# Local-attention scores in four quarters of the TensorE array, with an unpadded key tile

### Which function is being tuned?

```
q, k, v = to_heads(q), to_heads(k), to_heads(v)      # 8 heads of 64
q = l2norm(q) * qs ; k = l2norm(k) * ksc
q, k = rotary_xpos(q, k)
# windows of 64 tokens; each sees itself and the window before it (zeros before the first)
bq = q.reshape(b, h, w, 64, d) * 8
bk, bv = look_around(bk), look_around(bv)            # 128 keys per window
sim  = einsum('bhwid,bhwjd->bhwij', bq, bk)          # 64 queries x 128 keys x 64 features
sim  = where(mask, -max, sim)
out  = einsum('bhwij,bhwjd->bhwid', softmax(sim), bv)
x = x + out @ wo ; then token shift, layer norm, gated feed-forward, x = x + ...
```

### What does the change do?

The key tile `kZ`, with a zero-padded copy per head, becomes `kN` with one copy per pair: both heads in their own 64 partitions. VectorE writes it with one product over 128 partitions instead of two over 64. The scores of a head now contract over its own 64 partitions: rows 0 to 63 or 64 to 127 of the array, and as before columns 0 to 63 or 64 to 127 by window, so four quarters are used. The head of rows 0 to 63 writes the first bank of the region, the other head the second. With that the heads stand in S, `nmax`, `pT` and the sums in the order 0, 2, 4, 6, 1, 3, 5, 7 (`slot_of`), and the reads of the query norms and of `pT` are permuted to match. GpSimd clears only the 64 leading tokens of `kN`.

```diff
@@ -301,7 +301,7 @@
     sq = sb("sq", [P, 2, L])
     root, rnorm = sb("root", [P, 2, PAIRS, TILES, 2]), sb("rnorm", [P, 2, PAIRS, TILES, 2])
     pa, pb = sb("pa", [P, 2, L]), sb("pb", [P, 2, L])
-    ab, qT, kZ = sb("ab", [P, PAIRS, L]), sb("qT", [P, PAIRS, L]), sb("kZ", [P, PAIRS, 2, WIN + L])
+    ab, qT, kN = sb("ab", [P, PAIRS, L]), sb("qT", [P, PAIRS, L]), sb("kN", [P, PAIRS, WIN + L])
     v = sb("v", [P, NW_T, TILES, INNER])
     S = sb("S", [P, TILES, HEADS, SLOTS])
     nmax, nbias = sb("nmax", [P, TILES, HEADS]), sb("nbias", [P, TILES, HEADS])
@@ -327,6 +327,9 @@
     def spread(c):
 
         return (k.Wb, rW) if c % 2 == 0 else (k.Ub, rU)
+
+    def slot_of(h):
+        return PAIRS * (h % 2) + h // 2
 
     def half(par):
 
@@ -410,11 +413,12 @@
             def scores(l, i):
                 reg, r = pair(i)
                 r.start(pe, f"s{l}.{i}", a.masked_ready, TILES * l + i + 1)
-                for h in range(HEADS):
+                for c in range(PAIRS):
                     for w in range(NW_T):
                         t0 = i * P + w * WIN
-                        last = mm(reg[64 * w:64 * w + 64, h // 4, (h % 4) * P:(h % 4 + 1) * P],
-                                  qT[:, h // 2, t0:t0 + WIN], kZ[:, h // 2, h % 2, t0:t0 + SLOTS], start=True, stop=True)
+                        for par in range(2):
+                            last = mm(reg[64 * w:64 * w + 64, par, c * P:(c + 1) * P],
+                                      qT[half(par), c, t0:t0 + WIN], kN[half(par), c, t0:t0 + SLOTS], start=True, stop=True)
                 last.then_inc(r.full, 1)
 
             def prob_T(l, i):
@@ -430,7 +434,7 @@
                 for h in range(HEADS):
                     for w in range(NW_T):
                         last = mm(k.Wb[64 * (h % 2):64 * (h % 2) + 64, (h // 2) * P + w * WIN:(h // 2) * P + (w + 1) * WIN],
-                                  v[:, w, i, h * DH:(h + 1) * DH], pT[:, i % 2, h, w * WIN:(w + 1) * WIN],
+                                  v[:, w, i, h * DH:(h + 1) * DH], pT[:, i % 2, slot_of(h), w * WIN:(w + 1) * WIN],
                                   start=True, stop=True)
                 last.then_inc(rW.full, 1)
 
@@ -515,8 +519,7 @@
             for par in range(2):
                 nc.gpsimd.memset(kiZ[half(1 - par), par, :], 0.0)
             for par in range(2):
-                nc.gpsimd.memset(kZ[half(1 - par), :, par, :], 0.0)
-                last = nc.gpsimd.memset(kZ[half(par), :, par, 0:WIN], 0.0)
+                last = nc.gpsimd.memset(kN[half(1 - par), :, 0:WIN], 0.0)
             last.then_inc(a.zeroed, 1)
             pool.wait_ge(a.zeroed, 1)
             nc.gpsimd.tensor_copy(k.x_in[:, :, :], k.x_next[:, :, :]).then_inc(a.x_kept, 1)
@@ -577,7 +580,7 @@
                 act.wait_ge(a.nbias_ready, TILES * l + i + 1)
                 for h in range(HEADS):
                     last = op(S[:, i, h, :], S[:, i, h, :], ACT.Exp, bias=nbias[:, i, h:h + 1],
-                              scale=rnorm[:, Q, h // 2, i, h % 2:h % 2 + 1], accum_out=rsum[:, i, h:h + 1])
+                              scale=rnorm[:, Q, h % PAIRS, i, h // PAIRS:h // PAIRS + 1], accum_out=rsum[:, i, h:h + 1])
                 last.then_inc(a.prob_ready, 1)
 
             def copy_v(l, i):
@@ -720,8 +723,7 @@
                 dve.wait_ge(a.ab_ready, 8 * l + c + 1)
                 reg, r = spread(c)
                 dve.wait_ge(r.full, r.nth(f"rk{l}.{c}"))
-                link(ve.tensor_tensor(kZ[half(0), c, 0, WIN:], ab[half(0), c, :], reg[half(0), :], ALU.mult))
-                ve.tensor_tensor(kZ[half(1), c, 1, WIN:], ab[half(1), c, :], reg[half(1), :], ALU.mult).then_inc(a.k_ready, 1)
+                ve.tensor_tensor(kN[:, c, WIN:], ab[:, c, :], reg, ALU.mult).then_inc(a.k_ready, 1)
 
             def mask_max(l, i):
                 reg, r = pair(i)
@@ -732,8 +734,8 @@
                 dve.wait_ge(a.masked_ready, TILES * l + i + 1)
                 ve.tensor_reduce(nmax[:, i, :], S[:, i, :, :], AX.X, ALU.max, negate=True).then_inc(a.max_ready, 1)
                 dve.wait_ge(a.max_ready, TILES * l + i + 1)
-                ve.tensor_tensor(nbias[:, i, :].rearrange("p (c e) -> p c e", e=2),
-                                 nmax[:, i, :].rearrange("p (c e) -> p c e", e=2), rnorm[:, Q, :, i, :],
+                ve.tensor_tensor(nbias[:, i, :].rearrange("p (e c) -> p e c", e=2),
+                                 nmax[:, i, :].rearrange("p (e c) -> p e c", e=2), rnorm[:, Q, :, i, :].rearrange("p c e -> p e c"),
                                  ALU.mult).then_inc(a.nbias_ready, 1)
 
             def recips(l, i):
```

### Where does the old version spend its time?

How to read it: one execution, slowest core, us unless ns; L and a number is a source line. 1 busy time by engine, 2 the same in 40 slices (tenths; PEclk the granted TensorE clock), 3 DMA queues, 4 the chain that set the end, 5 groups by cost and what they waited for, 6 DMA issues and landing times. The chain is left out here.

```text
span 1633.7 us, 22979 instructions
## 1 busy us (share of the span) xinstructions
PE 1154.4 (71%) x8816; PEld 755.5 (46%) x8816; DVE 992.6 (61%) x1835; ACT 623.1 (38%) x1381; POOL 251.6 (15%) x172
## 2 busy tenths in 40 slices
PE   2777876578497777569749687756856868684785
PEld 2454542456255354146526445325643545532563
DVE  2575856676356574767527567386842948637773
ACT  0352445233225354524322525543332442553332
POOL 0320302001122131101012122120001302111000
PEclk9998975789689898579959889857977989866897
DMA  5000001553000000165200000026410000005530
GB/s 212 1 1 1 1 1 52 94 78 48 5 1 1 1 1 15 39 110 77 32 5 1 1 0 2 14 71 98 72 19 4 1 1 1 1 14 106 90 55 10
DMA packets 231276, 54.51 MB, mean 33 GB/s; under 512 B 220048, under 2 KB 230800, under 8 KB 230800
## 3 DMA queue, kind: packets, MB, share of 16 engines
q1 hardware_dynamic: 231152, 52.86, 17.8%
HBM read 45.37 MB, written 7.47 MB: 32 GB/s over the span
## 5 line engine op out<-in xcount | busy, mean ns | idle before, releaser
L1129 PE MATMUL PS<-onehot,CX 128*96 128x512 bf16 x320 | 91.9, 422 | 93.5 <-DVE onehot L1358 90.6
L1381 DVE TENSOR_REDUCE xnT<-PS 32x64 f32<-32x192 f32 x256 | 90.8, 355 | 69.2 <-ACT V L1307 65.6
L579 ACT ACTIVATE S<-S,nbias,rnorm 128x128 f32<-128x128 f32 x256 | 122.3, 479 | 25.8 <-DVE nbias L735 25.8
L1299 ACT ACTIVATE KC<-PS 96x1024 bf16<-96x1024 f32 x64 | 65.1, 1018 | 126.2 <-PE PS L1129 126.2
L1358 DVE TENSOR_SCALAR onehot<-idxb,consts 128x1024 bf16<-128x1024 f16 x160 | 77.6, 537 | 52.9 <-DMA idxb<-idx_scratch 48.7
L566 ACT ACTIVATE sq<-PS 128x512 f32<-128x512 f32 x64 | 38.2, 597 | 178.1 <-PE PS L376 178.1
L1135 PEld LDWEIGHTS PS<-onehot,XR 128*96 128x96 bf16 x1280 | 87.5, 134 | 25.6 <-DVE KR L1364 16.1
L1129 PEld LDWEIGHTS PS<-onehot,CX 128*96 128x96 bf16 x320 | 36.9, 132 | 126.6 <-DVE onehot L1358 101.5
L700 DVE SCALAR_TENSOR_TENSOR pb<-PS,wts,consts 128x512 f32<-128x512 f32 x64 | 48.0, 750 | 77.0 <-PE PS L376 75.1
L1135 PE MATMUL PS<-onehot,XR 128*96 128x128 bf16 x1280 | 92.1, 232 | 3.2 <-DVE KR L1364 2.9
L1364 DVE CAST KR<-PS 96x1024 bf16<-96x1024 f32 x64 | 78.1, 1220 | 26.7 <-PE PS L1135 25.7
(11 more groups left out here) (218 smaller groups left out, 2649.9 us busy)
## 6 DMA issues: line engine op xcount, KB each, us to landing
idxb<-idx_scratch SPq DMA_DIRECT2D x64, 256.0 KB, 4.9
q3c<-q_scratch SPq DMA_DIRECT2D x96, 96.0 KB, 3.0
q3r<-q_scratch SPq DMA_DIRECT2D x96, 96.0 KB, 3.8
q_scratch<-q3s SPq DMA_DIRECT2D x16, 384.0 KB, 2.5
wts<-weights_dram SPq DMA_DIRECT2D x1, 4825.5 KB, 20.6
consts<-consts_dram SPq DMA_DIRECT2D x1, 2612.5 KB, 9.0
x_next<-x_dram SPq DMA_DIRECT2D x5, 256.0 KB, 6.5
out<-soft_kr SPq DMA_DIRECT2D x16, 64.0 KB, 1.7
```

Of the source, the lines that this page charges most:

```text
L579: last = op(S[:, i, h, :], S[:, i, h, :], ACT.Exp, bias=nbias[:, i, h:h + 1], scale=rnorm[:, Q, h // 2, i, h % 2:h % 2 + 1], accum_out=rsu ...
L1129: last = mm(k.Z[0:96, e, :], k.CX[:, j, :], onehot[:, n % 2, j, e * 512:(e + 1) * 512], start=(j == 0), stop=(j == i))
L1299: op(KC[:, i % 2, :, :].rearrange("p t (g r) -> p t g r", g=GR)[:, :, :, q * RB:(q + 1) * RB], k.Z[0:96, :, :].rearrange("p a (r g t) -> p ...
L1381: last = ve.tensor_reduce(SN[32 * g:32 * g + 32, :, 8 * o:8 * o + 8].rearrange("p h t -> p t h"), part, AX.X, ALU.add)
```

### How long did it take before?

| | us |
|---|---|
| median of 3 runs (1638.55 to 1643.65) | 1639.14 |
| the profiled execution | 1635.37 |
| its span, first to last instruction | 1633.7 |
| TensorE busy, 8816 matmuls | 1154.4 (71% of the span) |
| VectorE busy | 992.6 (61%) |
| ScalarE busy | 623.1 (38%) |
| GpSimd busy | 251.6 (15%) |
| scores, line 416: 1024 passes, 275 ns mean | 61.2 |
| key products, lines 723 and 724, 32 each | 21.7 and 22.1 |
| clearing of `kZ`, lines 518 and 519, 8 each | 16.6 and 2.8 |
| mean granted TensorE clock | 0.828 of full |

### What was predicted before the run?

The prediction saw TensorE and VectorE late in turn around the score stage, then VectorE and ScalarE as the bound. Its terms, 6.3 + 7.0 + nothing for the rest = 13.3 us, gave 1626 us from the 1639.14 median; range 1610 to 1642.

### Faster or slower?

Run time went down by 1.3%.

| | before | after |
|---|---|---|
| median, range, runs, side by side | 1638.85 (1630.84 to 1643.65, 4 runs) | 1616.9 (1613.84 to 1621.96, 4 runs) |
| ratio of the two, 95% interval | | 0.9874 [0.9827, 0.9921] |
| profiled execution, its span | 1635.37, 1633.7 | 1617.48, 1615.9 |
| mean granted TensorE clock | 0.828 | 0.819 |

The kernel is 1.3% faster, some 22 us against the 13.3 forecast. The time lies in the forecast's own range, but two terms of the sum moved: one gain was priced at nothing, and one loss came that the forecast did not expect.

A forecast was written before the change was run, and what follows sets the result against it.

The forecast's parts named there:

- What bounds the stage: Score stage: TensorE late ahead of it, VectorE at the hand-over, TensorE until the first mask, then VectorE and ScalarE.
- Part one: Key product before the scores: one instead of two halves removes TensorE's idle time ahead of the scores, 6.3 us.
- rival (d): Start of the score stage: something unseen sets it, so the change does not reach the end; 1639 us, chance 0.07.
- Part two: Scores in quarters: four passes at a time save 0.87 us per tile; tile 0 alone counts, eight times, 7.0 us.
- (a): Scores: row halves don't overlap, two passes still take 0.107 us, the quarters gain zero; 1633 us, chance 0.20.
- (c): Scores: the quarters take turns, 3.4 us a tile; 1678 us, chance 0.03.
- VectorE's wait for the scores: Score stages, a sign: 12.6 us before, about the same or less in each though the stage starts 0.9 to 2.0 earlier.
- Part three: The rest: GpSimd's smaller clears cost nothing, their one wait being covered by the query projection; at most 3.4 us, once.
- still a full clock in the stage: Score stage, a sign expected in the profile after: TensorE's granted clock stays at full there.
- the time between the first mask and the first transposes grows: Score stage, a sign that the forecast is wrong, if this time increases in the profile after.
- rival (b): Score stage: less TensorE work lets the clock fall inside it, before tile 2's scores; 34 us price, 1660, chance 0.08.

The follow-up runs named there:

- e1: The changed kernel with only the key product back in two halves of 64 partitions; 1624.81 us, ratio 0.9926 to the kernel before.
- e3: The changed kernel with two GpSimd clears of the old size put back, into a part of S nobody needs then; 1621.7 us, ratio 0.9909 to the kernel before.
- e7: The kernel before the change, with one GpSimd wait more so its large clears follow VectorE's four scalings; 1631.93 us, ratio 0.9984 to the kernel before.
- e5: The changed kernel with scores contracting over all 128 rows instead of quarters, output not the reference's; 1612.39 us, ratio 0.9874 to the kernel before.
- e4: The changed kernel with scores of tile 2 computed three times and of tile 3 twice, same result; 1600.06 us, ratio 0.9789 to the kernel before.
- e2: The changed kernel with all heads of rows 0 to 63 issued first, then rows 64 to 127; 1623.39 us, ratio 0.9927 to the kernel before.
- e6: The kernel with repeated scores (tile 2 three times, tile 3 twice) plus seven unread matmuls per stage; 1594.14 us, ratio 0.9764 to the kernel before.

### Why was the prediction right, and where it was not?

**What bounds the stage** was read rightly: TensorE late ahead of the scores, VectorE at the hand-over, then the masks. e1 brings the idle time back by the key product alone.

**Part one**, 6.3 us: measured 6.3. All eight stages start right behind the values, so rival (d) falls, and the 32 key products take 22.0 us, by this row of the groups of the kernel after (after the bar: busy us, mean ns of one; then idle time before them and what ended it):

```profile
L726 DVE TENSOR_TENSOR kN<-ab,PS 128x512 f32<-128x512 f32 x32 | 22.0, 687 | 8.9 <-PE PS L401 5.3 <-POOL qT L531 3.1
```

**Part two**, 0.87 us a tile and 7.0 in all: measured (1.98 - 1.10) = 0.88 for 32 passes and 6.7 on the path, so it is four at a time and rivals (a) and (c) fall. The rule of the Trainium skill (TensorE: Matmul & The Clock Gate, Part 3), matmuls strictly in program order, would have given two passes in 0.107 us by the prediction's working; here four go in 0.110, and the measurement decides. VectorE's wait for the scores stayed the same though the stage starts earlier, as expected (who waited for the scores in the kernel after: us, times):

```profile
  DVE S L731: 12.9, 8
```

**Part three**, the clears at nothing, **is the step that failed**. The prediction asked only who *waits* for them, found ScalarE's copy, and saw that covered. It did not ask what runs *beside* them. Three of the four batches lost 2 us of VectorE there, 6.0 us in all, on the way to TensorE's first work of the batch; e3 brings them back and e7 takes them away in the kernel before. The number stood in the profile before, in its group of scalings, first row; the second fence is the same group after:

```profile
L652 DVE TENSOR_SCALAR pT<-x_next,mv,rstd 128x128 f32<-128x128 f32 x16 | 10.8, 833 | 0.1
```

```profile
L655 DVE TENSOR_SCALAR pT<-x_next,mv,rstd 128x128 f32<-128x128 f32 x16 | 4.8, 384 | 0.1
```

A scaling of 128 columns that takes 0.83 us on the mean, where one in the quiet takes 0.34, asks for its reason. The Trainium skill (SBUF — State Buffer, section "Who interferes with whom") has one: VectorE's operations of one tensor with scalars can take the port pair that it shares with GpSimd, and the second to come then waits for the whole of the other's instruction. The rows agree in the length, 2.19 us of one scaling beside a clear of 2.08 and 2.21 beside one of 2.01; they don't show the order, since the scaling's record starts 0.02 and 0.11 us ahead of the clear's. By three such waits an estimate of the term would have been some 6.2.

**The clock.** The prediction expected "still a full clock in the stage" and named, as a sign against it, that the time between the first mask and the first transposes grows. It grew, by 0.6 to 0.8 us in each stage, 5.7 us in all. So rival (b)'s mechanism came in the stage that it named, but later than the point on which its price hung: tile 2's scores still ran at full clock (1.10 us), and the clock fell in the value projection behind them, ahead of tile 3's scores. Nor did its price of 34 come: one value projection a stage ran slow, 3.25 to 3.67 us instead of 1.98 (12.3 us in all), the clock was back at full for the next, and the slack ahead of VectorE's copy took somewhat over half of it. What made room for it is the faster scores: TensorE idled 2.79 us ahead of that projection, against 1.03 in e5 and 1.04 in e4, where the clock held in all eight stages.

The idle time does not decide it alone, though. With 1.01 to 1.04 us of it at this place (the kernel before, e4 to e7) the clock held in all 40 stages; with 2.78 or 2.79 in the change and in e3 it fell in all sixteen; but with 2.78 in e1 it fell in four of eight, and with 2.15 in e2 in three of eight. What decides between those stages is not shown.

**The sum.** 6.3 + 6.7 + 6.0 - 5.7 = 13.3 us, by chance the 13.3 of the forecast, by other terms. The remaining 4.5 of the span's 17.8 are the last two rows of the table, and those were only argued: in `project` the half-clock stretches behind the stage lie elsewhere than before (the first transposes to the residual are 2.1 us shorter in all, that residual to the one after the feed-forward 3.6), and the other programs are longer by 3.5. **What stays open** is that alignment: outside of `project`, where the code is the same, the profiled executions of e4, e5 and e6 took 816.8 to 819.5 us, that of the change 829.7 and that of the kernel before 826.2, and no experiment moved the clock there alone. The median's 9.1 us below 1626 is thus not explained term by term.

### What carries over to other kernels?

When an edit shortens TensorE's work off the path, ask what it idles afterwards and read the granted clock there; where the clock falls inside the stage that sets the time, idle slots filled with repeated matmuls can be worth nearly as much as the edit. Read the stretches behind too: in e6 the clock that was held at one place fell at the next. Of an instruction that is removed, ask not only who waits for it but who is slow beside it: the mean duration of a group, against the same instruction in a quiet place, tells. To use quarters of the array, put the products of different quarters next to each other in the list.

### What did the runs show of the hardware?

- Four quarters ran together though each product takes two passes: 32 more passes took 0.88 us (1.98 less 1.10). With the row halves apart in the list, 32 took 1.59 (1.10 with quarters side by side, 1.97 before the change).
- Beside a GpSimd clear of 64 x 2304, which took 2.08 and 2.01 us, one of VectorE's scalings took 2.19 and 2.21 us; it takes 0.34 by itself.
- The granted clock went from full to about half (0.54 from 101.9 to 105.4) after TensorE had idled 2.79 us ahead of a value projection, and held at 1.00 in the same stage where it idled 1.03 or 1.04 there (e5, e4). In e1 it fell in four stages and held in four after 2.78 us.
- Redundant matmuls in waiting time made the kernel 0.9% and 1.1% faster than the change (ratios 0.9789 and 0.9764 to the kernel before, against 0.9874). The clock that they kept in the score stage accounts for 5.7 us of it; the rest is not explained term by term.
